# A graph layer ahead of two expert levels: routing steps moved between block products, weight work spread over blocks

## The chip, the core and the metric

The kernel runs on one core of a Trainium2 chip. The metric is the device time of one launch in microseconds. The core has TensorE (PE, its weight loads PEld), VectorE (DVE), ScalarE (ACT), GpSimd (POOL) and SyncE (SP); each works through its own instructions in order and waits on semaphores for the others. DMAs are issued by SP, ACT and POOL.

## What is computed

With x of 2048 x 256 and adj of 2048 x 2048, both float32, layernorm without parameters:

```python
n1 = layernorm(x)
dis = (adj.sum(1) + 1e-8) ** -0.5
x1 = x + (dis[:, None] * adj * dis[None, :]) @ n1 @ W.T + b
xr = layernorm(x1)
h0 = moe_level(xr, Wr0, W1_0, b1_0, W2_0, b2_0)   # 4 experts
h1 = moe_level(h0, Wr1, W1_1, b1_1, W2_1, b2_1)   # 8 experts
out = x1 + h1
```

An expert level takes a softmax over the experts for each row, lets the two most probable experts see the row (the others see zeros), applies relu(row W1 + b1) W2 + b2 with 1024 hidden units for every expert, and sums the results weighted by the probabilities.

## The kernel before

The kernel is written with hand-placed semaphores: each engine has one program, and the order of its lines is the order of the work. Matrices are split into a high and a low float16 part, and a product is the sum of three float16 products.

A front loads adj row block by row block, scales and transposes it into `R` (16 blocks of 128 columns, high and low, slots 0 to 7 of 8192 elements), and makes u = layernorm(x) W.T, kept as `v`. Then comes the **graph stage**, which the change is about: 16 row blocks in 4 groups of 4 (`GB`, `NG`), worked from the last group of block columns to the first. For block q = 4 g + b:

- TensorE computes the product, 48 matmuls into one of two PSUM buffers `Y` (`product`, L1325 to L1343); it waits until x1 of block q - 2 is made.
- GpSimd adds the bias to the block of x that SyncE has loaded (L874); SyncE loads it (L780) once the bias add of block q - 2 is done.
- VectorE makes x1 = product x scale + that sum, and its statistics (L1148 to L1155); GpSimd makes the reciprocal deviation `rstd` (L880); VectorE makes the normalised rows `xr` (L1162). SyncE stores x1 (L791).
- TensorE transposes xr (`route_t_pe`, L449), ScalarE copies it (`route_copy_act`, L457), TensorE makes the routing logits (`route_logits_pe`, L464).

Once per group of four blocks, a group later: VectorE's picks (`route_picks_dve`, L500 to L532, with ScalarE's exponential L485 in between) find the two best experts of each row; TensorE counts places, the position sums (`route_pos_pe`, L477 to L480); VectorE turns them into row numbers (`route_slots_dve`, L539 to L551). Each block's rows are packed as float16 high part (ScalarE, `pack_act`, L569), low part and id (VectorE, `pack_dve`, L576 and L578) into `rows`, one place for each b, and GpSimd sends them with two indirect DMAs a block, the scatters, into the arena of the first expert level (`scatter_pool`, L587).

Beside this each group prepares one expert's weights of the first level: SyncE loads two halves of 1 MB (`w_load`, L305 and L307), ScalarE squares them (`w_square`, L322), TensorE sums (`w_sum`, L332), VectorE makes the scale (`w_scale`, L345 to L352), ScalarE rounds the high part (`w_high`, L366), and VectorE splits off the low part (`w_low`, L373).

What sets the order before: `in_groups` runs a group body with flags `new` (this group's products) and `old` (the routing of the group before); the first two groups are written out, the others run in a loop on every engine. TensorE does transpose b - 1 and, one block later, logits right behind product b, and the position sums at b = 2. VectorE scales the weights at b = 0, splits both halves behind the rows of b = 0, does the picks at b = 1 and the row numbers at b = 2. ScalarE waits for the picks at b = 1, rounds both halves at b = 0, squares both at b = 3. SyncE issues both weight halves at b = 1, ahead of the x load of b = 2. GpSimd sends blocks 0 and 1 of the old group at b = 3 and blocks 2 and 3 at b = 0 of the next. `pack_act` and `route_slots_dve` wait until the scatters of the group before have left `rows` (L567, L548), since every group packs into the same place.

After the last group, the tail: the last routing, GpSimd's last scatters, the table of tiles (`table_dve`), pad rows, and then the first tile of the expert level, whose load waits for all scatters (`tile_load`, L664 and L665). The expert levels follow.

Of the kernel before, what the change touches and what calls it, by code (L numbers as in the profile page):

```python
# [18 lines left out]
P = 128  # L19
# [3 lines left out]
def bass_gnn_moe(nc, x, adj, gnn_W, gnn_b, Wr0, W1_0, b1_0, W2_0, b2_0, Wr1, W1_1, b1_1, W2_1, b2_1, out):  # L23
    T, D = x.shape
    NB = T // P
# [28 lines left out]
    with ctx:  # L54
# [96 lines left out]
        slot = [sb("slot0", [P, 1, GB, 2], I32), sb("slot1", [P, NG, GB, 2], I32)]  # L151
# [382 lines left out]
        def route_slots_dve(dve, l, g):  # L534
# [18 lines left out]
        def rows_of(l, q, b):  # L553

            return rows[:, b] if l == 0 or q < NB + GB else rows_1[:, (q - NB) // GB - 1, b]

        def slots_of(l, g):
            return slot[l][:, g - NG if l else 0]
# [175 lines left out]
        def _(sp):  # L734
# [33 lines left out]
            def group_gnn(g, new, old):  # L768
# [4 lines left out]
                for b in range(GB):  # L773
# [19 lines left out]
            in_groups(sp, group_gnn, 2)  # L793
# [39 lines left out]
        def _(pool):  # L833
# [32 lines left out]
            def group_gnn(g, new, old):  # L866
                for b in range(GB):
# [21 lines left out]
            in_groups(pool, group_gnn, 2)  # L889
# [56 lines left out]
        def _(act):  # L946
# [37 lines left out]
            def group(l):  # L984
                def body(g, new, old):
                    G = g + NG * l
                    for b in range(GB):
                        q = G * GB + b
                        if old and not new and b == 0:
                            route_copy_act(act, q - 1, GB - 1)  # L990
                            route_exp_act(act, l, G - 1)
                        if old:
                            pack_act(act, l, q - GB, b)
                        if old and new and b == 0:
                            route_copy_act(act, q - 1, GB - 1)
                        if old and new and b == 1:
                            route_exp_act(act, l, G - 1)
                        if new and b:
                            route_copy_act(act, q - 1, b - 1)
                        if l == 0 and new and old and b == 0:  # L1000
                            w_high(act, *turn_gnn(g - 1))
                        if l == 0 and new and b == GB - 1:
                            w_square(act, *turn_gnn(g))
                return body

            in_groups(act, group(0), 2)
# [40 lines left out]
            in_groups(act, group(1), NG)  # L1047
# [8 lines left out]
        def _(dve):  # L1056
# [73 lines left out]
            def group_gnn(g, new, old):  # L1130
                for b in range(GB):
                    q, h = g * GB + b, b % 2
                    if old and not new and b == GB - 1:
                        w_scale(dve, "gnn", *turn_gnn(g - 1))
                    if old and not new and b == 0:
                        route_picks_dve(dve, 0, g - 1, NB - GB * g)
                    if old:
# [362 lines left out]
```

## Time and profile before

| | |
|---|---|
| median of 3 runs | 882.27 us (881.7 to 884.43) |
| the profiled execution | 888.55 us |
| its span in the trace | 886.7 us |
| granted TensorE clock over the span | 0.883 |
| PE busy | 700.3 us (79%) |
| DVE, ACT, POOL busy | 510.6, 439.8, 296.3 us |

All positions in the trace are microseconds from the start of the span. The graph stage runs from 107.10 (first product) to 232.21 (end of the last product), the tail from there to 265.16 (first matmul of the expert level). A row of a timeline gives start, duration, engine, line, operation and tiles, and in brackets the idle time of the engine before it with what ended it. A matmul starts every 0.11 us at full clock and lasts longer, so the place of a product is best read from where the next instruction starts. Tile names in the trace are those of the memory that is used: the x block is `yout`, x1 too, and the bias sum is `xT`.

### The profile page before, as it was taken

The page shows a single profiled execution, that of the slowest core. Times are in us where ns is not written, and L with a number is a line of the kernel's source. Part 1 is how long each engine was busy: PE and PEld are TensorE (multiplying, and loading weights), DVE is VectorE, ACT ScalarE, POOL GpSimd, SP SyncE. Part 2 cuts the span into 40 slices and gives each one's busy share as a digit, 9 for nine tenths or more (in the row PEclk, how much of TensorE's full clock was granted, in tenths as well). Part 3 has the DMA queues.
Part 4 walks back from the last instruction along what each step waited for, and adds up shares of the span by engine and source line. Part 5 has one row for each costly group of instructions (what it writes and reads, how often), then busy time and mean ns, then how long its engine had stood idle before and what let it go on. Part 6 is the DMA issues. An engine that isn't in the chain of part 4 may idle for free. (4 is left out here: it accounts for less than half of the span.)

```text
span 886.7 us, 21286 instructions
## 1 busy us (share of the span) xinstructions
PE 700.3 (79%) x5784; PEld 597.0 (67%) x5785; DVE 510.6 (58%) x1263; ACT 439.8 (50%) x740; POOL 296.3 (33%) x429
## 2 busy tenths in 40 slices
PE   5676598967509999999999586049999999999951
PEld 4555487857408787778888364038878888888840
DVE  4899846555464667776455377516764444444418
ACT  5888615414316777775544032138774444555410
POOL 4555211444441234443222125603442222222210
PEclk9989899879659999999999755569999999999985
DMA  9766155345135344432211412544422222122426
GB/s 271 224 210 212 24 162 158 87 149 172 59 110 135 92 142 137 115 115 49 47 47 38 179 61 76 182 128 130 122 67 49 52 55 47 47 49 52 138 73 237
DMA packets 107381, 99.75 MB, mean 112 GB/s; under 512 B 67009, under 2 KB 93058, under 8 KB 105090
## 3 DMA queue, kind: packets, MB, share of 16 engines
q1 hardware_dynamic: 97618, 75.45, 30.0%
q0 software_dynamic: 7296, 19.97, 6.2%
q10 hardware_dynamic: 2416, 3.70, 1.5%
q8 instruction: 26, 0.43, 0.2%
q14 instruction: 25, 0.20, 0.1%
HBM read 60.25 MB, written 30.47 MB: 102 GB/s over the span
## 5 line engine op out<-in xcount | busy, mean ns | idle before, releaser
L1021 ACT ACTIVATE U<-Z,tprm 128x256 f32<-128x256 f32 x352 | 177.2, 557 | 188.7 <-PE Z L1398 150.5
L1396 PE MATMUL Z<-xT,R 128*128 128x256 f16 x704 | 194.8, 277 | 43.9 <-DMA xT<-arena 40.9
L913 POOL DMA_INDIRECT ys<-yout,yid x88 | 108.3, 1230 | 326.4 <-DVE yout L1182 296.2
L1410 PE MATMUL Y<-R,U 128*128 x704 | 192.0, 273 | 16.5 <-DVE yout L1182 16.5
L1397 PE MATMUL Z<-xT,R 128*128 128x256 f16 x704 | 194.6, 276 | 0.0
L1398 PE MATMUL Z<-xT,R 128*128 128x256 f16 x704 | 194.5, 276 | 0.0
L1411 PE MATMUL Y<-R,U 128*128 x704 | 192.0, 273 | 0.0
L1412 PE MATMUL Y<-R,rows 128*128 x704 | 191.9, 273 | 0.0
L1203 DVE TENSOR_TENSOR rows<-U 128x512 f16<-128x512 f32 x176 | 121.9, 693 | 121.1 <-ACT U L1027 118.1
L1396 PEld LDWEIGHTS Z<-xT,R 128*128 x704 | 71.0, 101 | 58.0 <-issue 49.1
L1201 DVE CAST U<-U 128x512 f16<-128x512 f32 x88 | 39.3, 446 | 88.2 <-ACT U L1021 88.2
L1410 PEld LDWEIGHTS Y<-R,U 128*128 128x128 f16 x704 | 68.9, 98 | 28.8 <-issue 21.0
L1340 PE MATMUL Y<-U,R 128*128 128x256 f16 x256 | 74.5, 291 | 3.8 <-DVE U L1126 3.8
L1398 PEld LDWEIGHTS Z<-xT,R 128*128 x704 | 69.8, 99 | 9.0
L1397 PEld LDWEIGHTS Z<-xT,R 128*128 x704 | 69.8, 99 | 8.3
L1341 PE MATMUL Y<-U,R 128*128 128x256 f16 x256 | 74.4, 291 | 0.0
L1411 PEld LDWEIGHTS Y<-R,U 128*128 128x128 f16 x704 | 68.9, 98 | 8.3
L1342 PE MATMUL Y<-U,R 128*128 128x256 f16 x256 | 74.3, 290 | 0.0
L1412 PEld LDWEIGHTS Y<-R,rows 128*128 128x128 f16 x704 | 68.9, 98 | 7.7
L366 ACT ACTIVATE R<-stage,wscl 128x2048 f32 (+1 forms) x24 | 47.6, 1999 | 44.3 <-DVE wscl L352 34.6
L587 POOL DMA_INDIRECT arena<-rows,slot x40 | 45.4, 1134 | 51.1 <-DVE rows L578 38.7
L457 ACT ACTIVATE xT<-PX 128x256 f32<-128x256 f32 x32 | 12.2, 382 | 95.0 <-PE PX L449 95.0
(225 smaller groups left out, 1106.6 us busy)
## 6 DMA issues: line engine op xcount, KB each, us to landing
stage<-in_L_ffn_W_dram SPq DMA_DIRECT2D x24, 1024.0 KB, 5.9
stage<-in_adj_dram SPq DMA_DIRECT2D x8, 1024.0 KB, 6.4
U<-in_adj_dram SPq DMA_DIRECT2D x8, 1024.0 KB, 5.3
R<-ys SPq DMA_DIRECT2D x16, 512.0 KB, 6.9
yout<-in_x_dram SPq DMA_DIRECT2D x32, 128.0 KB, 2.9
pad_rows<-zeros SPq DMA_DIRECT2D x8, 256.0 KB, 5.5
x_dram<-yout SPq DMA_DIRECT2D x16, 128.0 KB, 2.5
R<-x_dram SPq DMA_DIRECT2D x1, 2048.0 KB, 10.3
```

The costliest lines, as they stand in the source:

```text
L913: pool.indirect_dma_start(ys[l], bass.IndirectOffsetOnAxis(ap=yid[:, h, i:i + 1], axis=0), yout[:, h, i, :], None).then_inc(y_sent[h], 16)
L1021: act.activation(hid[:, c, :], Z[:, c, :], ACT.Relu, bias=tprm[:, h, 2 + c:3 + c], scale=tprm[:, h, 0:1]).then_inc(hid_made, 1)
L1203: dve.tensor_tensor(hid_lo[:, h, 2 * q:2 * q + 2, :], hid[:, 2 * q:2 * q + 2, :], hid_hi[:, h, 2 * q:2 * q + 2, :], ALU.subtract).then_inc ...
L1340: pe.matmul(Y[:, b % 2, :], hi, v[:, j, 0, :], start=(j == 0), stop=False)
L1341: pe.matmul(Y[:, b % 2, :], hi, v[:, j, 1, :], start=False, stop=False)
L1342: ins = pe.matmul(Y[:, b % 2, :], lo, v[:, j, 0, :], start=False, stop=(j == NB - 1))
L1396: pe.matmul(Z[:, c, :], hi, xT[:, h, k, :], start=(k == 0), stop=False)
L1397: pe.matmul(Z[:, c, :], hi, xT[:, h, KD + k, :], start=False, stop=False)
L1398: ins = pe.matmul(Z[:, c, :], lo, xT[:, h, k, :], start=False, stop=(k == KD - 1))
L1410: pe.matmul(Y[:, i, :], hid_hi[:, h, c, block], hi, start=(c == 0), stop=False)
L1411: pe.matmul(Y[:, i, :], hid_hi[:, h, c, block], lo, start=False, stop=False)
L1412: ins = pe.matmul(Y[:, i, :], hid_lo[:, h, c, block], hi, start=False, stop=(c == FC - 1))
```

## The change

The group bodies of the graph stage are written anew on each engine; those of the second level keep their order under the name `group_mid`.

- TensorE: the transpose of block q - 2 and the logits of block q - 3 stand behind product q; the position sums stand at b = 3, the weight sums stay at b = 0.
- VectorE: x1 and its statistics come first, then the pack of the old block, then the normalised rows; weight scale and the split of the first half at b = 0, of the second half at b = 1, picks at b = 2, row numbers at b = 3.
- ScalarE: rounding of one half at b = 0 and one at b = 1; exponential at b = 2; squares of one half at b = 2 and one at b = 3.
- SyncE: the first weight half at b = 1, the second at b = 2; two blocks of pad rows in each of the four groups.
- GpSimd: one block's scatters per block, behind the `rstd` of that block.
- Rows of groups 1 to 3 are packed into slots 4, 3 and 2 of `R`, whose block columns the products have used; `pack_act` waits for those products in place of the scatters, and row numbers have a place for each group.
- SyncE, GpSimd, ScalarE and VectorE have all four groups written out; TensorE still has two in a loop.

```diff
-        slot = [sb("slot0", [P, 1, GB, 2], I32), sb("slot1", [P, NG, GB, 2], I32)]
+        slot = [sb(f"slot{l}", [P, NG, GB, 2], I32) for l in range(2)]
...
-            for b in range(GB):
-                if l == 0 and some(2 * 16 * g):
-                    dve.wait_ge(rows_sent[b], 2 * 16 * g)
...
+            G = q // GB - NG * l
+            if l == 0 and G > 0:
+                return R[:, (NG + 1 - G) * WSLOT:(NG + 2 - G) * WSLOT][:, b * 2 * RW:(b + 1) * 2 * RW].rearrange("p (r w) -> p r w", r=2)
...
-            elif some((q - b) * 8):
-                act.wait_ge(rows_sent[b], (q - b) * 8)
+            elif q >= GB:
+                act.wait_ge(graph_summed, q - b + GB)
...
-                    if b == 1:
-                        w_load(sp, *turn_gnn(g))
-                    if isinstance(g, int):
-                        store_pad_rows(EM // 2 * g + b)
+                    if b == 1 or b == 2:
+                        w_load(sp, *turn_gnn(g), ms=(b - 1,))
+                    if b >= 2:
+                        store_pad_rows(2 * g + b - 2)
...
-            in_groups(sp, group_gnn, 2)
+            in_groups(sp, group_gnn, NG)
...
-                    if old and b == GB - 1:
-                        for b2 in range(2):
-                            scatter_pool(pool, 0, g - 1, q - b - GB + b2, b2)
                     if new:
                         pool.wait_ge(var_made, NB + q + 1)
...
-                    if b == 0 and (not isinstance(g, int) or g >= 2):
-
-                        for b2 in range(2, GB):
-                            scatter_pool(pool, 0, g - 2, g * GB - 2 * GB + b2, b2)
+                    if old and b == GB - 1:
+                        scatter_pool(pool, 0, g - 1, q - b - GB, 0)
+                    if g >= 2 and b < GB - 1:
+                        scatter_pool(pool, 0, g - 2, (g - 2) * GB + b + 1, b + 1)
                 if not new:
-                    for b2 in range(2, GB):
+                    for b2 in range(1, GB):
                         scatter_pool(pool, 0, g - 1, g * GB - GB + b2, b2)
...
+            def group_gnn(g, new, old):
+                for b in range(GB):
+                    q = g * GB + b
+                    if not new and b == 2:
+                        route_exp_act(act, 0, g - 1)
+                    if not new and b < 2:
+                        route_copy_act(act, q - 2, b)
+                    if old:
+                        pack_act(act, 0, q - GB, b)
+                    if new and q >= 2:
+                        route_copy_act(act, q - 2, b)
+                    if old and new and b == 2:
+                        route_exp_act(act, 0, g - 1)
+                    if old and new and b < 2:
+                        w_high(act, *turn_gnn(g - 1), ms=(b,))
+                    if new and b >= 2:
+                        w_square(act, *turn_gnn(g), ms=(b - 2,))
...
-                    if old and not new and b == GB - 1:
-                        w_scale(dve, "gnn", *turn_gnn(g - 1))
-                    if old and not new and b == 0:
-                        route_picks_dve(dve, 0, g - 1, NB - GB * g)
-                    if old:
-                        pack_dve(dve, 0, q - GB, b, (NB - GB + GB + b) - GB * g)
-                    if old and new and b == 0:
-                        w_scale(dve, "gnn", *turn_gnn(g - 1))
                     if new:
                         dve.wait_ge(graph_summed, q + 1)
...
+                    if not new and b == 2:
+                        route_picks_dve(dve, 0, g - 1, NB - GB * g)
+                    if old:
+                        pack_dve(dve, 0, q - GB, b, (NB - GB + GB + b) - GB * g)
+                    if new:
                         dve.wait_ge(rstd_made, NB + q + 1)
...
-                    if old and new and b == 1:
+                    if old and b == (0 if new else 3):
+                        w_scale(dve, "gnn", *turn_gnn(g - 1))
+                    if old and new and b < 2:
+                        w_low(dve, *turn_gnn(g - 1), ms=(b,))
+                    if old and new and b == 2:
                         route_picks_dve(dve, 0, g - 1, NB - GB * g)
-                    if old and b == (2 if new else 0):
+                    if old and b == (3 if new else 2):
                         route_slots_dve(dve, 0, g - 1)
-                    if old and new and b == 0:
-                        w_low(dve, *turn_gnn(g - 1))
...
+            def group_gnn(g, new, old):
+                for b in range(GB):
+                    q = g * GB + b
+                    if new:
+                        product(g, b)
+                    if old and new and b == 0:
+                        w_sum(pe, "gnn", *turn_gnn(g - 1))
+                    if (new or b < 2) and (old or b >= 2):
+                        route_t_pe(pe, q - 2, (b - 2) % GB)
+                    if (new or b < 3) and (old or b >= 3):
+                        route_logits_pe(pe, 0, g if b == 3 else g - 1, q - 3, (b - 3) % GB)
+                    if old and b == (3 if new else 2):
+                        route_pos_pe(pe, 0, g - 1)
+                    if not new and b == 3:
+                        w_sum(pe, "gnn", *turn_gnn(g - 1))
```

## Rows read from the trace of the kernel before

**Rows 1.** Windows, groups 1 to 3: stretch, length, busy us (x instructions), PEclk, DMA, GB/s.

```profile
132.83:163.84 31.01, 27.09 (x237) 23.30 (x237) 19.24 (x61) 11.69 (x16) 5.61 (x9) 0.89 0.48 136
163.84:198.46 34.62, 27.32 (x236) 23.69 (x236) 19.76 (x62) 11.98 (x16) 16.36 (x18) 0.85 0.39 127
198.46:232.21 33.75, 26.72 (x232) 23.17 (x232) 19.94 (x61) 11.82 (x15) 14.83 (x17) 0.85 0.38 124
```

**Rows 2.** Timeline of TensorE: products, transposes and position sums in groups 0 and 1.

```profile
120.70 0.27 PE L1340 MATMUL Y<-U,R 128*128 128x256 f16 x1
...
125.94 0.38 PE L449 MATMUL PX<-ident,xr 128*128 128x128 f32 x2
...
126.52 0.27 PE L1340 MATMUL Y<-U,R 128*128 128x256 f16 x1
...
132.19 0.44 PE L449 MATMUL PX<-ident,xr 128*128 128x128 f32 x2 [0.26 <-DVE xr L1162]
...
150.00 0.27 PE L1342 MATMUL Y<-U,R 128*128 128x256 f16 x1
...
154.94 0.19 PE L477 MATMUL Z<-tot,ones 128*128 128x4 f16 x1 [2.61 <-DVE disp L529]
...
155.34 0.37 PE L1340 MATMUL Y<-U,R 128*128 128x256 f16 x1
...
163.25 0.38 PE L449 MATMUL PX<-ident,xr 128*128 128x128 f32 x2
```

**Rows 3.** Timeline of VectorE in group 1 and at product 7's end.

```profile
138.60 0.16 DVE L345 TENSOR_SCALAR wnorm<-PT 128x2 f32<-128x2 f32 x1 [0.31 <-PE PT L332]
...
142.88 4.60 DVE L373 SCALAR_TENSOR_TENSOR R<-stage,wscl,R 128x2048 f16<-128x2048 f32 x2
147.40 0.73 DVE L576 SCALAR_TENSOR_TENSOR rows<-xr,lv,rows 128x512 f16<-128x512 f32 x1
...
148.13 0.47 DVE L1148 SCALAR_TENSOR_TENSOR yout<-Y,gscale,xT 128x256 f32<-128x256 f32 x1
...
150.22 0.41 DVE L1162 TENSOR_SCALAR xr<-yout,mv,rstd 128x256 f32<-128x256 f32 x1 [0.66 <-POOL rstd L880]
150.54 0.17 DVE L500 TENSOR_REDUCE rs<-Z 128x4 f32<-128x16 f32 x1
...
154.71 0.17 DVE L529 TENSOR_TENSOR disp<-rt 128x16 f16<-128x16 f32 x1
...
163.55 0.48 DVE L1148 SCALAR_TENSOR_TENSOR yout<-Y,gscale,xT 128x256 f32<-128x256 f32 x1 [0.54 <-PE Y L1342]
```

**Rows 4.** Timeline of ScalarE: rounding of both weight halves in group 1.

```profile
140.02 3.90 ACT L366 ACTIVATE R<-stage,wscl 128x2048 f16<-128x2048 f32 x2 [0.76 <-DVE wscl L352]
```

**Rows 5.** L587, all scatters of the stage (ns min/median/max), and one beside VectorE's split.

```profile
L587 POOL DMA_INDIRECT arena<-rows,slot x32: 956/962/2521, 163.3 to 256.1; - x32
...
176.17 1.97 POOL L587 DMA_INDIRECT arena<-rows,slot  x1 [0.30 <-issue]
```

**Rows 6.** L305's landings; first weight halves on SyncE; bias adds that wait for x.

```profile
DMA to landing us min/median/max: 4.9/5.7/5.9
...
145.28 0.38 SPq L305 DMA_DIRECT2D stage<-in_L_ffn_W_dram  x1
...
157.64 0.72 POOL L874 TENSOR_TENSOR xT<-yout,bB 128x256 f32<-128x256 f32 x1 [7.46 <-DMA yout<-in_x_dram]
...
177.51 0.40 SPq L305 DMA_DIRECT2D stage<-in_L_ffn_W_dram  x1
...
187.38 0.73 POOL L874 TENSOR_TENSOR xT<-yout,bB 128x256 f32<-128x256 f32 x1 [2.60 <-DMA yout<-in_x_dram]
```

**Rows 7.** Timeline of the tail: GpSimd's last eight scatters (first, last), then SyncE's tile load.

```profile
246.75 1.45 POOL L587 DMA_INDIRECT arena<-rows,slot  x1 [6.08 <-DVE rows L578]
...
256.09 2.52 POOL L587 DMA_INDIRECT arena<-rows,slot  x1 [0.30 <-DVE prm L438]
...
261.09 0.43 SPq L664 DMA_DIRECT2D xid<-arena  x1
```

More of the change, by code:

```diff
@@ L1006, in _, with group_mid @@
-            in_groups(act, group(0), 2)
+            def group_mid(g, new, old):
+                G = g + NG
+                for b in range(GB):
+                    q = G * GB + b
+                    if old and not new and b == 0:
+                        route_copy_act(act, q - 1, GB - 1)
+                        route_exp_act(act, 1, G - 1)
+                    if old:
+                        pack_act(act, 1, q - GB, b)
+                    if old and new and b == 0:
+                        route_copy_act(act, q - 1, GB - 1)
+                    if old and new and b == 1:
+                        route_exp_act(act, 1, G - 1)
+                    if new and b:
+                        route_copy_act(act, q - 1, b - 1)
@@ L1007, in _ @@
+            in_groups(act, group_gnn, NG)
             pads(act, 0, range(1, EXPERTS[0], 2))
@@ L1046, in _ @@
             results_done(0)
-            in_groups(act, group(1), NG)
+            in_groups(act, group_mid, NG)
             pads(act, 1, range(1, EXPERTS[1], 2))
@@ L1162, in group_gnn @@
                         dve.tensor_scalar(xr[:, b, :], xn[:, h, :], mv[:, h, 0:1], rstd[:, h:h + 1], ALU.subtract, ALU.mult).then_inc(xr_made, 1)
[L1163 removed]
+                    if old and b == (0 if new else 3):
[3 more added lines that the diff above has]
+                    if old and new and b == 2:
                         route_picks_dve(dve, 0, g - 1, NB - GB * g)
[L1165 removed]
+                    if old and b == (3 if new else 2):
                         route_slots_dve(dve, 0, g - 1)
[L1167 to L1170 removed]
+            in_groups(dve, group_gnn, NG)
             table_dve(dve, 0)
@@ new lines, in group_gnn @@
+            def group_gnn(g, new, old):
+                for b in range(GB):
+                    q = g * GB + b
+                    if new:
+                        product(g, b)
+                    if old and new and b == 0:
+                        w_sum(pe, "gnn", *turn_gnn(g - 1))
[7 more added lines that the diff above has]
+                        w_sum(pe, "gnn", *turn_gnn(g - 1))
@@ new lines, in group_mid @@
+            def group_mid(g, new, old):
+                G = g + NG
+                if new:
+                    if g == 0:
+                        pe.wait_ge(cb_loaded, 2 * GB * 16)
+                    pe.wait_ge(coef_kept, 1)
+                for b in range(GB):
+                    q = G * GB + b
+                    if new:
+                        pe.wait_ge(xr_made, q - 1)
+                        pe.matmul(Y[:, b % 2, :], cT_all[CW * b:CW * (b + 1), g * P:(g + 1) * P], CB[CW * b:CW * (b + 1), :], start=True, stop=True).then_inc(corr_made, 1)
+                    if b == 0 and old:
+                        route_t_pe(pe, q - 1, GB - 1)
+                        route_logits_pe(pe, 1, G - 1, q - 2, GB - 2)
+                        if not new:
+                            route_logits_pe(pe, 1, G - 1, q - 1, GB - 1)
+                    if b == 1:
+                        if new:
+                            route_t_pe(pe, q - 1, 0)
+                        if new and old:
+                            route_logits_pe(pe, 1, G - 1, q - 2, GB - 1)
+                    if b >= 2 and new:
+                        route_t_pe(pe, q - 1, b - 1)
+                        route_logits_pe(pe, 1, G, q - 2, b - 2)
+                    if b == 2 and old:
+                        route_pos_pe(pe, 1, G - 1)
@@ L1380, in count @@
                 pe.matmul(p_cnt[:, 0:EXPERTS[l]], ones16[:, :], tot[:, 0:EXPERTS[l]], start=True, stop=True).then_inc(counts_made, 1)
-            in_groups(pe, group(0), 2)
+            in_groups(pe, group_gnn, 2)
             count(0)
@@ L1460, in _ @@
             peaks_pe(pe, 2, 2)
-            in_groups(pe, group(1), NG)
+            in_groups(pe, group_mid, NG)
             count(1)
```

61 lines of the change are left out of this document (4 added, 57 removed).

## The prediction, made before the changed kernel ran

> **What bounds the kernel now.** I read the profile by stage first: the windows of the three later groups of the graph stage [rows 1], to see how long a group of four block products lasts and at which clock. Then TensorE in order of time [rows 2], for what stands between the products. Then the chains that feed it: VectorE, ScalarE and the one scatter beside a weight split [rows 3 to 5], the loads on SyncE's queue [rows 6], and the end of the stage [rows 7]. The reader is to see three things.
>
> First, a product is cheap and the gaps are not. At full clock a product takes 120.70 to 125.94 = 5.24 us, a transpose with its logits 125.94 to 126.52 = 0.58 us [rows 2]. Four of each, 0.4 us of position sums and 0.4 us of weight sums make some 24 us, but the groups last 31.0, 34.6 and 33.8 us [rows 1]. Between the third and fourth product of group 1, TensorE goes from its last matmul at 150.00 to the next product at 155.34 [rows 2]: it waits for a transpose (VectorE's normalised rows), then 2.61 us for VectorE's picks. After that idling the next product takes 155.34 to 163.25 = 7.91 us, 2.67 more than its neighbours, and the granted clock of these windows is 0.85 to 0.89: part of that product ran at the lower of the two levels, 1.2 instead of 2.4 GHz.
>
> Second, VectorE is late because its work of a group is serial and is put first: two weight splits of 4.60 us together stand in front of the next block's rows, and the x block that this needs lies in SyncE's queue behind both 1 MB weight halves. In group 2 the first half is issued at 177.51 and the bias add that needs the x block starts at 187.38, after 9.87 us; in group 1 it is 145.28 to 157.64, 12.36 us, with pad rows in between [rows 6].
>
> Third, what ends the stage is not TensorE: after the last picks, GpSimd issues eight scatters from 246.75 to 256.09 + 2.52 = 258.61, having idled 6.08 us before them, and the first tile's load follows at 261.09 [rows 7]. Everything behind that load is untouched, so I forecast when these scatters end.
>
> **The change part by part.** Time is counted from E, the end of a group's first product; the chain is mostly VectorE's.
>
> *Group 0.* TensorE has one transpose with logits fewer ahead of product 4 (0.58) and no longer waits for rows 3 (126.52 + 5.24 = 131.76 to 132.19, 0.43) [rows 2]. Product 4 starts at 132.83 - 1.01 = 131.82, so E = 137.06 in group 1.
>
> *Block 0 of a group.* x1 starts 0.30 after E (163.25 to 163.55); x1 with its statistics takes 148.13 to 150.22 less the wait of 0.66 for GpSimd's rstd, 1.43 [rows 2, 3]. The pack of the old rows (147.40 to 148.13, 0.73) now fills that wait, then the normalised rows take 0.41: together 2.57, at E + 2.87. Weight scale, with the hand-over to ScalarE, is 138.60 to 140.02 = 1.42, to 4.3 [rows 3, 4]. ScalarE's rounding of the first half is 3.90 / 2 = 1.95, to 6.25; the split of that half 4.60 / 2 = 2.30, to 8.55 [rows 3, 4]. VectorE now waits out the 1.95, which it used for other work before. The second half's rounding runs beside the next block's rows.
>
> *Block 1.* 2.57 for the rows, to 11.1, and the second split 2.30, to 13.4. Product 2's end, E + 12, is no later.
>
> *Block 2.* Here is the wait that the change adds. SyncE issues the first weight half only when the first split is done, E + 8.6, and the x load of this block stands behind that wait, in the program and in the queue. The store of x1 and the second half come after it, so only 1 MB is ahead. A first half lands in 4.9 to 5.9 us, median 5.7 [rows 6]; the x block is an eighth of its size, and I take 6.0 for both: landed at 14.6, bias add 0.72, x1 at 15.4. VectorE has stood ready since 13.4: 2.0 us idle. The ends of this unknown: nothing (below that VectorE is the limit), and the 12.36 us of group 1, 6.4 more than I take. The nearest row is the 5.7, with the same 1 MB and nothing ahead. Then 2.57, to 18.0, and the picks, 150.54 to 154.88 = 4.34 [rows 3], to 22.3; position sums 0.06 + 0.40; the next group's first product starts at E + 22.8. TensorE had finished product 3 near E + 17.9 and idles about 4.5 us, as it did in group 1 before; so I charge the next product 7.91 (bounds 5.24 and 7.91). The transposes themselves no longer wait: two products back, their rows exist.
>
> *What costs nothing.* The two moved products of slack cover transposes and logits as long as the rows of two blocks ago are ready; without that cover each is 0.58. Packing on ScalarE loses its wait for the scatters, and rows in places of their own wait only for products long past; cover gone, about VectorE's 0.73 a pack. The scatters are spread, two DMAs a block, on GpSimd behind the rstd of that block and ahead of the next bias add; 1.33 each (246.75 to 256.09 is seven of them) fits in a block. The pad rows, two per group instead of eight in the first two groups, move behind the x load that matters. ScalarE's weight square of the next half is behind its exponential, and is read only a group later. The third groups of ScalarE, VectorE, GpSimd and SyncE become straight code; I take their steps from group 1, which is straight code already.
>
> *Sum.* A group takes 22.8 + 7.9 = 30.7 us from product to product, group 1 with its fast first product 22.8 + 5.2 = 28.0. Product 8 starts at 137.06 + 22.8 = 159.9, product 12 at 190.6, and the picks of group 2 end at 190.6 + 7.9 + 22.3 = 220.8. In the tail: 0.25, the last rows 2.57, the row numbers 1.0 (an estimate: four dependent steps spaced as in the picks), so GpSimd may start at 224.6. Six of group 2's eight scatters now stand there as well, with the two ahead of them 8 x 1.33 = 10.7, while group 3's picks pass beside them (two packs and the 4.34 of the picks are over well before); then group 3's eight take what they took before, 11.86 with the weight split beside the last. End: 247.2 against 258.61, 11.4 us earlier. By place: 1.0 us in group 0, 3.0 in group 1 (28.0 for 31.0), 3.9 in group 2 (30.7 for 34.6), and 3.5 in group 3 and the tail, where the last picks no longer stand behind a late last product.
>
> The profiled execution took 888.55 us with a span of 886.7; the sum gives 877. The median of the runs shown, 882.27, is 0.7% lower, and the same 11 us taken off gives **871 us**. This main case by itself spans 867 to 877: 1 us less or 1.5 more a group for the landing, 2.7 less for each of two slow products, and VectorE's steps slower by 0.5 in places.
>
> **Rivals.** *The wait for x is covered and the clock holds (faster still).* If the x block lands by E + 13, group 1 saves 2.0. In groups 2 and 3 GpSimd limits it: rstd at 10.6, a scatter 0.96 (the median), the next beside the second split 1.97 [rows 5], bias add, x1 at 14.7: 0.7 each. With the shorter idling the two slow products may save 2.67 each, of which 1.35 is lost again, since GpSimd's bias add stands behind two scatters. In all 6 us: 865. For it: a first half has landed in 4.9 us. Against: that still is after E + 13.4.
> The Trainium skill (SBUF — State Buffer, "SBUF: two separate sides") makes the pair of SBUF ports that VectorE and GpSimd share an exclusive lock: the later instruction blocks until the earlier one is over, not at half speed. The trace agrees in that the scatter beside a split took 1.97 us; by the lock the second scatter would end at 14.4 and x1 start at 15.2, which speaks against putting the splits next to scatters in each block and makes this rival 866.
>
> *The x load is as late as before (slower).* Place: SyncE, block 2 of each group, behind the half of the weights. Price: at 12.36 us from issue to bias add, x1 starts at 21.7 instead of 15.4, picks, position sums and the next product with it, 6.3 us in each of three groups, 19 in all: 890. It decides from 3.8 us a group, a landing of 9.8 us; at the 9.87 of group 2 the kernel stays where it is, 882. For it: the same queue, the same order, scatters beside it. Against: in both rows two halves were ahead, not one.
>
> **How the numbers follow.** Main case 0.55, faster rival 0.17, x late enough to cancel the gain 0.10, late enough to lose 0.18. A measurement of this kernel can tell about 0.3%, 2.6 us, from no change. So faster 0.72, within 0.10, slower 0.18. The range, 862 to 886, holds the main case, the faster rival, the cancelled case and part of the slower one.
>
> **What would show it.** Right: first products of groups 1 to 3 about 28 to 31 us apart; VectorE idle some 2 us for GpSimd's bias add in block 2; TensorE waiting only for the picks, not for transposes; GpSimd without its 6 us of idling in the tail; the last scatter near 247. Wrong: a bias add over 9 us after its weight half; transposes that wait again; scatters that hold up the bias adds; a last scatter after 256.

## The result and the profile after

The changed kernel takes 879.21 us (median of 14 runs, 877.14 to 881.76) against 884.56 us (881.67 to 886.03) for the kernel before on the same chip: ratio 0.9946, 95% interval 0.9933 to 0.996. It is 0.54% faster where the forecast, 871 for 882.27, was 1.3%: the sign was right, the gain less than half.

The profiled execution after took 878.34 us, span 876.5. I count the stage from TensorE's first product to SyncE's first tile load: 253.39 - 105.89 = 147.50 us, before 261.09 - 107.10 = 153.99 (the load in [rows 7]). The first product begins at the lower clock level and took 6.70 to 8.18 us over the traces of this case, with the same code ahead of it in each, 7.30 here and 8.14 before: chance, as far as these traces show. Without it the stage fell from 145.85 to 140.20, by 5.65 us, close to what the medians show (5.35). The two profiled executions are 10.2 us apart; 6.49 of that is the stage with its first product, and the other 3.7 (1.2 ahead of the stage, 2.5 behind it) lie where the change left the order alone. The expectations below count the whole stage, to a point 0.1 to 0.2 us ahead of the tile load's row: 147.3 and 153.9. All line numbers below are those of the kernel in question. The windows of groups 1 and 2, in the columns of [rows 1]:

```profile
129.71:158.54 28.83, 24.60 (x237) 22.07 (x236) 17.44 (x52) 13.43 (x17) 5.75 (x8) 0.99 0.43 129
158.54:191.31 32.77, 25.95 (x234) 22.76 (x235) 18.94 (x61) 11.96 (x18) 17.03 (x17) 0.92 0.48 145
```

Group 1 went from 31.01 to 28.83 us (forecast 28.0), group 2 from 34.62 to 32.77 (forecast 30.7). The granted clock rose from 0.89 and 0.85 to 0.99 and 0.92. TensorE around the start of group 2, in order of time:

```profile
157.93 0.18 PE L477 MATMUL Z<-tot,ones 128*128 128x4 f16 x1 [3.26 <-DVE disp L529]
...
158.54 0.39 PE L1348 MATMUL Y<-U,R 128*128 128x256 f16 x1
...
165.13 0.50 PE L332 MATMUL PT<-wstat,ones 128*128 128x1 f32 x4
```

What TensorE waits for ahead of a group is the picks (disp, 3.26 us), no longer a transpose. The matmuls of product 8 come 0.21 us apart at first and 0.11 later, the lower of the two levels and then the higher: 158.54 to 165.13 = 6.59 us, product 12 took 7.26, where [rows 2] had 7.91. All other products behind the first take 5.24 us.

So a part of what fell is product time, and group windows do not show it well. Before, the last product of groups 1, 2 and 3 is the slow one (7.91, 7.44 and 7.42 us, 7.05 more than three at 5.24); after, it is the first of groups 2 and 3 (3.37 more than two at 5.24), and group 1 has none. In the changed kernel this excess does not even set x1, which waits in both blocks for GpSimd's bias add until after the product's end; the next rows show it for block 8. How much of the 5.65 us comes from the shorter products is not shown by itself.

Now VectorE, from the row numbers at 162.87 on; product 8 ends at 165.13:

```profile
162.87 0.25 DVE L548 TENSOR_REDUCE slot<-rt 128x4 int32<-128x16 f32 x2
167.44 0.48 DVE L1149 SCALAR_TENSOR_TENSOR yout<-Y,gscale,xT 128x256 f32<-128x256 f32 x1 [4.33 <-POOL xT L874]
...
168.80 0.74 DVE L576 SCALAR_TENSOR_TENSOR R<-xr,lv,R 128x512 f16<-128x512 f32 x1
169.46 0.16 DVE L578 COPY R<-ids 128x2 int32<-128x2 int32 x1
170.00 0.41 DVE L1168 TENSOR_SCALAR xr<-yout,mv,rstd 128x256 f32<-128x256 f32 x1 [0.39 <-POOL rstd L877]
...
173.97 2.35 DVE L373 SCALAR_TENSOR_TENSOR R<-stage,wscl,R 128x2048 f16<-128x2048 f32 x1 [2.14 <-ACT R L366]
...
179.11 2.35 DVE L373 SCALAR_TENSOR_TENSOR R<-stage,wscl,R 128x2048 f16<-128x2048 f32 x1
183.14 0.48 DVE L1149 SCALAR_TENSOR_TENSOR yout<-Y,gscale,xT 128x256 f32<-128x256 f32 x1 [1.68 <-issue]
```

x1 (L1149) does not start 0.30 us after the product but 2.31, and waits for GpSimd's bias add (in block 12, 0.69). The rows of block 0 take 167.44 to 170.41 = 2.97 us instead of 2.57. Before block 2, VectorE is idle 1.68 us. GpSimd says why:

```profile
160.77 0.99 POOL L877 TENSOR_TENSOR rstd<-vare,half 128x1 f32<-128x1 f32 x1 [1.61 <-DVE vare L1156]
164.11 1.21 POOL L587 DMA_INDIRECT arena<-rows,slot  x1 [2.36 <-DVE slot L548]
165.62 0.97 POOL L587 DMA_INDIRECT arena<-rows,slot  x1 [0.30 <-issue]
166.61 0.75 POOL L874 TENSOR_TENSOR xT<-yout,bB 128x256 f32<-128x256 f32 x1
168.96 1.01 POOL L877 TENSOR_TENSOR rstd<-vare,half 128x1 f32<-128x1 f32 x1 [1.60 <-DVE vare L1156]
...
178.94 1.17 POOL L587 DMA_INDIRECT arena<-rows,slot  x1 [0.19 <-issue]
180.41 1.88 POOL L587 DMA_INDIRECT arena<-rows,slot  x1 [0.30 <-issue]
182.32 0.73 POOL L874 TENSOR_TENSOR xT<-yout,bB 128x256 f32<-128x256 f32 x1
```

The scatters of old block 0 stand at b = 3, ahead of the next group's first bias add. They can't start before VectorE's row numbers (slot, 162.87), which are late in that block; so the bias add of block 8, whose x lands near 162.6 (the first experiment shows it), starts at 166.61. `rstd` (L877) takes 0.99 to 1.01 us where VectorE packs beside it. In block 2 the bias add (182.32) follows directly on a scatter of 1.88 us that runs beside the second split. In group 1, where no scatters stand on GpSimd yet, it does wait for the load:

```profile
144.44 0.38 SPq L305 DMA_DIRECT2D stage<-in_L_ffn_W_dram  x1
144.92 0.41 SPq L780 DMA_DIRECT2D yout<-in_x_dram  x1
...
149.86 0.72 POOL L874 TENSOR_TENSOR xT<-yout,bB 128x256 f32<-128x256 f32 x1 [3.08 <-DMA yout<-in_x_dram]
```

From the weight half's issue to the bias add, 5.4 us; 12.36 in [rows 6]. Last the tail, GpSimd and then SyncE:

```profile
222.56 0.72 POOL L874 TENSOR_TENSOR xT<-yout,bB 128x256 f32<-128x256 f32 x1 [2.38 <-DMA yout<-in_x_dram]
...
228.09 1.04 POOL L587 DMA_INDIRECT arena<-R,slot  x1 [2.18 <-DVE R L576]
...
250.19 0.96 POOL L587 DMA_INDIRECT arena<-R,slot  x1 [0.30 <-issue]
...
253.39 0.43 SPq L664 DMA_DIRECT2D xid<-arena  x1
```

Sixteen scatters run from 228.09 to 251.15; the 6.08 us of idling in [rows 7] is gone, as forecast.

### The profile page after: what moved, and what is told of

It is laid out like the page before. It is cut to its first block and busy times, and to the rows that moved or that the text cites. A ratio compares the mean times of both kernels' runs of the same rounds, so it can differ in the third digit from the quotient of the medians.

```text
span 876.5 us, 21074 instructions
## 1 busy us (share of the span) xinstructions
PE 689.5 (79%) x5784; PEld 590.7 (67%) x5785; DVE 508.2 (58%) x1263; ACT 439.0 (50%) x740; POOL 300.7 (34%) x429
## 5 line engine op out<-in xcount | busy, mean ns | idle before, releaser
L1348 PE MATMUL Y<-U,R 128*128 128x256 f16 x256 | 72.5, 283 | 4.3 <-DVE U L1135 3.8
L1349 PE MATMUL Y<-U,R 128*128 128x256 f16 x256 | 72.3, 283 | 0.0
L1350 PE MATMUL Y<-U,R 128*128 128x256 f16 x256 | 72.1, 282 | 0.0
L373 DVE SCALAR_TENSOR_TENSOR R<-stage,wscl,R 128x2048 f32 (+1 forms) x24 | 56.3, 2350 | 9.4 <-ACT R L366 6.4
L587 POOL DMA_INDIRECT arena<-R,slot x48 | 51.4, 1071 | 25.7 <-issue 11.3
```

The source lines that it names most:

```text
L1348: pe.matmul(Y[:, b % 2, :], hi, v[:, j, 0, :], start=(j == 0), stop=False)
L1349: pe.matmul(Y[:, b % 2, :], hi, v[:, j, 1, :], start=False, stop=False)
L1350: ins = pe.matmul(Y[:, b % 2, :], lo, v[:, j, 0, :], start=False, stop=(j == NB - 1))
```

## The experiments

My theory after this reading: two orders on the engines took back what the forecast had counted, the scatter ahead of the bias add and the pack beside `rstd` (Theory A). Against it stood the x loads behind the weight halves, and that a part of the change does nothing. Each run has one trace. All runs in one table; the stage stands there with and without its first product, and a saving or cost in the text is one of the stage without it. The kernel before was timed on the same chip as each.

Products 8 and 12 run partly at the lower level in the changed kernel and in every variant of it, and took 6.57 to 8.00 us, in no order with the gap ahead of them (8.00 behind a gap of 7.01 in e2, 6.72 behind one of 12.84 in e5). That too looks like chance, and where x1 follows its product directly it passes into the stage: savings that differ by less than about 1 us are not told apart.

| kernel | stage, us | without first product | median, us | ratio to before, 95% interval |
|---|---|---|---|---|
| before | 153.99 | 145.85 | 884.4 to 884.8 | |
| changed kernel | 147.50 | 140.20 | 879.21 | 0.9946 (0.9933 to 0.996) |
| e1_bias_first | 145.38 | 137.90 | 878.64 | 0.9936 (0.9921 to 0.9951) |
| e2_pack_first | 144.80 | 137.78 | 877.60 | 0.9925 (0.991 to 0.994) |
| e3_x_early | 148.05 | 139.87 | 879.63 | 0.9942 (0.9927 to 0.9957) |
| e4_all_three | 143.66 | 136.25 | 875.42 | 0.9899 (0.9882 to 0.9915) |
| e5_one_place | 159.68 | 152.24 | 892.80 | 1.0089 (1.0071 to 1.0107) |
| e6_t_one_late | 148.26 | 140.82 | 880.50 | 0.9951 (0.9933 to 0.9968) |
| e10_w_together | 157.28 | 150.23 | 890.25 | 1.0073 (1.005 to 1.0097) |
| e8_one_two | 142.82 | 135.62 | 875.96 | 0.9903 (0.9887 to 0.992) |
| e9_x_block2 | 141.96 | 135.26 | 874.74 | 0.9893 (0.9873 to 0.9913) |
| e11_bias2 | 141.51 | 134.51 | 875.31 | 0.9897 (0.9879 to 0.9914) |
| e12_low_block1 | 146.13 | 138.32 | 878.41 | 0.9925 (0.9907 to 0.9943) |

**The scatter behind the bias add (e1).**

```diff
+                    if g >= 2 and b == 0:
+                        scatter_pool(pool, 0, g - 2, (g - 2) * GB, 0)
                     if new:
                         pool.wait_ge(var_made, NB + q + 1)
...
-                    if old and b == GB - 1:
-                        scatter_pool(pool, 0, g - 1, q - b - GB, 0)
...
```

> GpSimd sends block 0 of the old group behind the first bias add of the next group instead of ahead of it; nothing else differs from the changed kernel. Theory A (the missing gain went to GpSimd's order: the scatter waits for the row numbers and the bias add stands behind it): product 8's x1 starts 0.3 us after its product instead of 2.3, product 12's 0.3 instead of 0.7, and the time from the first product to the first tile load falls from 147.5 to about 145 us. Theory B (what is missing is the x load behind the weight half, as a longer wait in block 2): the start of x1 in block 2 is set by the load and nothing is gained, 147 to 148 us. Theory C (VectorE's own serial work is longer than I counted): x1 starts earlier, but the picks end no earlier than before by more than 0.5 us.

Theory A: 2.3 us less, of which 0.65 is product 12 (6.61 us for 7.26). GpSimd at the same place, then VectorE:

```profile
162.59 0.74 POOL L874 TENSOR_TENSOR xT<-yout,bB 128x256 f32<-128x256 f32 x1 [0.72 <-DMA yout<-in_x_dram]
164.76 1.21 POOL L587 DMA_INDIRECT arena<-rows,slot  x1 [1.43 <-DVE slot L548]
...
165.73 0.48 DVE L1149 SCALAR_TENSOR_TENSOR yout<-Y,gscale,xT 128x256 f32<-128x256 f32 x1 [1.97 <-PE Y L1350]
```

The bias add starts ahead of the scatter, and x1 waits for the product (Y), as the forecast had it. The ratios of this kernel and the changed one overlap; it is the trace that shows the step.

**The pack away from `rstd` (e2).**

```diff
+                    if old and new and b in (0, 2, 3):
+                        pack_dve(dve, 0, q - GB, b, (NB - GB + GB + b) - GB * g)
                     if new:
                         dve.wait_ge(graph_summed, q + 1)
...
-                    if old:
+                    if old and not (new and b in (0, 2, 3)):
                         pack_dve(dve, 0, q - GB, b, (NB - GB + GB + b) - GB * g)
```

> VectorE packs the old rows ahead of x1 in blocks 0, 2 and 3, where it waits for x1 anyway, instead of beside GpSimd's rstd. Theory A (the pack beside it makes rstd take 1.0 us instead of 0.55, in every block): rstd takes 0.55 us in these blocks and 1.0 still in block 1; the rows follow x1's start by 2.5 instead of 3.0 us; first product to first tile load about 3 us shorter, 144.5. Theory B (rstd is long for another reason, such as the straight code): rstd stays at 1.0 and nothing is gained, or up to 1 us is lost.

Theory A: 2.4 us less, although product 12 took 8.00 us for 7.26. GpSimd's `rstd` and VectorE's rows of block 8:

```profile
166.84 0.48 DVE L1151 SCALAR_TENSOR_TENSOR yout<-Y,gscale,xT 128x256 f32<-128x256 f32 x1 [3.59 <-POOL xT L874]
...
168.35 0.57 POOL L877 TENSOR_TENSOR rstd<-vare,half 128x1 f32<-128x1 f32 x1 [1.60 <-DVE vare L1158]
...
168.95 0.41 DVE L1170 TENSOR_SCALAR xr<-yout,mv,rstd 128x256 f32<-128x256 f32 x1 [0.68 <-POOL rstd L877]
```

`rstd` is back at 0.57 us, the rows at 166.84 to 169.36 = 2.52. In block 1, where the pack stayed beside it, it still takes 0.99 to 1.01. The pack now lies in a wait that VectorE had anyway.

**The x loads of blocks 2 and 3 ahead of the first weight half (e3).** SyncE issues both at b = 1, as soon as the bias adds of two blocks before are done.

```diff
+                    if b < 2:
+                        load_x(b)
+                    if b == 1:
+                        load_x(2)
                     if b:
                         store_x1(g * GB + b - 1, g, b - 1)
+                    if b == 1:
+                        load_x(3)
```

> SyncE issues the x loads of blocks 2 and 3 ahead of the first weight half. Theory A (in groups 2 and 3 GpSimd's scatter beside the weight split, not the load, holds the bias add of block 2): VectorE's wait ahead of block 2 falls from 1.2 to near 0 in group 1 and stays at 1.7 in groups 2 and 3; block 3's x1 no longer waits for its load (0.8 us); first product to first tile load about 2 us shorter, 145.5. Theory B (the load is what holds block 2 in all three groups, as the prediction had it): 1.2 to 2 us in each group, 143 or less.

Theory A in its place and a miss in its size: 0.3 us less where 1.8 were expected. In group 1 VectorE no longer waits ahead of block 2. Rows of VectorE and GpSimd in group 2 say where the gain went:

```profile
182.80 0.48 DVE L1156 SCALAR_TENSOR_TENSOR yout<-Y,gscale,xT 128x256 f32<-128x256 f32 x1 [1.67 <-POOL xT L881]
...
187.37 0.72 DVE L514 TENSOR_TENSOR rt<-coef,p 128x16 f32<-128x16 f32 x1
...
187.96 0.74 POOL L881 TENSOR_TENSOR xT<-yout,bB 128x256 f32<-128x256 f32 x1
...
188.16 0.58 DVE L516 TENSOR_TENSOR rt<-rt,rank_e 128x16 f32<-128x16 f32 x1
```

Block 2's x1 still waits 1.67 us for GpSimd: in groups 2 and 3 the scatter holds the bias add, not the load. And the bias add of block 3, no longer waiting for its load, falls beside the picks: two of their steps take 0.72 and 0.58 us for 0.17, the picks 5.30 us for 4.35. (The first of the two begins 0.59 us ahead of the bias add's row, so these rows alone don't prove it; but the picks of groups 2 and 3 take 5.3 in the three kernels with this bias add beside them, e3, e4 and e10, and 4.35 in e1, e2, e8, e9 and e11, where it is elsewhere.) Product 12, at 7.99 us for 7.26, took a further part.

**All three edits together (e4).**

> The three edits together: bias add first, pack first, x loads early. Theory A: the gains add but for what GpSimd's scatter beside the split still holds in block 2: first product to first tile load 139 to 141 us instead of 147.5, and a ratio to the kernel before of 0.985 to 0.988. Theory C (VectorE's serial work or the scatters of the tail set the stage): less than half of that, above 144 us.

4.0 us less, between the two theories; the picks again took 5.3 us.

**Undone: rows in places of their own (e5).**

```diff
-            if l == 0 and G > 0:
-                return R[:, (NG + 1 - G) * WSLOT:(NG + 2 - G) * WSLOT][:, b * 2 * RW:(b + 1) * 2 * RW].rearrange("p (r w) -> p r w", r=2)
-            return rows[:, b] if G == 0 else rows_1[:, G - 1, b]
+            return rows[:, b] if l == 0 or G == 0 else rows_1[:, G - 1, b]
...
-            elif q >= GB:
-                act.wait_ge(graph_summed, q - b + GB)
+            elif some((q - b) * 8):
+                act.wait_ge(rows_sent[b], (q - b) * 8)
```

> Undoes one part: the packed rows of all groups go into the one tile of before, and ScalarE's pack waits again for the scatters of the group before; row numbers keep a place for each group. Stage means first product to first tile load; it is 147.3 us in the changed kernel, 153.9 before. Theory P (own places are needed since the scatters are now spread over the next group): blocks 2 and 3 of a group are packed only when scatters that were issued a block before have landed, VectorE's pack and with it the picks come 2 to 4 us later in groups 2 and 3, stage 151 to 156, ratio to before 0.999 to 1.003. Rival Q (the places hide nothing, the scatters have always landed): stage 147 to 148, ratio 0.994 to 0.996.

Theory P in kind, and more than it said: 12.0 us more. ScalarE's pack, VectorE's behind it, and a pack in the tail:

```profile
190.29 0.72 ACT L567 ACTIVATE rows<-xr,lv 128x512 f16<-128x512 f32 x1 [11.40 <-issue]
...
191.04 0.75 DVE L574 SCALAR_TENSOR_TENSOR rows<-xr,lv,rows 128x512 f16<-128x512 f32 x1 [4.23 <-ACT rows L567]
...
246.39 0.72 ACT L567 ACTIVATE rows<-xr,lv 128x512 f16<-128x512 f32 x1 [0.45 <-DMA arena<-rows,slot]
```

The pack of block 2 comes 4.23 us late in group 2 and delays the rows, and with them the picks; group 2 lasts 37.31 us. For this pack the trace names no releaser (issue); for that of the tail it names the landing of scatters (DMA arena<-rows,slot), the wait that the edit put back.

**Undone: transposes two products late (e6).** Back to one, with ScalarE's copies.

```diff
-                    if (new or b < 2) and (old or b >= 2):
-                        route_t_pe(pe, q - 2, (b - 2) % GB)
+                    if (new or b < 1) and (old or b >= 1):
+                        route_t_pe(pe, q - 1, (b - 1) % GB)
```

> Undoes one part: transposes of normalised rows stand one product behind again (and ScalarE's copies with them), not two; logits stay three products behind. Theory P (when a product ends, the rows of the block one product back do not exist yet in blocks whose rows come late): TensorE waits for rows once or twice a group, but only in time that it would otherwise have waited for picks, since VectorE is later still: stage 147 to 149, ratio 0.994 to 0.997. Rival Q (the two products are where the gain comes from): TensorE starts each next product 1 to 3 us later in each group, stage 151 to 156, ratio 0.999 or more.

Theory P: 0.6 us more, the ratio 0.9951 for 0.9946. The transposes from 125 to 195 (idle us of TensorE ahead of them, times) do wait again:

```profile
  DVE xr L1168: 3.0, 3
```

but it is time that the picks cost anyway: groups 1 and 2 last 28.79 and 32.67 us.

**Undone: weight work spread (e10).** Both halves loaded at b = 1, rounded and split at b = 0, squared at b = 3.

```diff
-                    if b == 1 or b == 2:
-                        w_load(sp, *turn_gnn(g), ms=(b - 1,))
+                    if b == 1:
+                        w_load(sp, *turn_gnn(g))
...
-                    if old and new and b < 2:
-                        w_low(dve, *turn_gnn(g - 1), ms=(b,))
+                    if old and new and b == 0:
+                        w_low(dve, *turn_gnn(g - 1))
```

> Undoes one part: both weight halves are loaded at block 1, ahead of the x block of block 2, rounded and split at block 0 and squared at block 3, as before; all else as changed. Theory P (the x load behind both halves now stands ahead of the picks): from the issue of the first half to the bias add it takes 10 to 12.4 us instead of 6, from E + 11, so x1 of block 2 at E + 21 to 23 instead of E + 15.5, picks and next product 5 to 7 us later in each of three groups; stage 160 to 167, ratio 1.008 to 1.016. Rival Q (VectorE's sum of work sets the group wherever the pieces stand): stage 147 to 150, ratio 0.994 to 0.998.

Theory P again, below its numbers: 10.0 us more where 13 to 20 were expected. SyncE, GpSimd and VectorE in block 2 of group 2:

```profile
180.25 0.38 SPq L305 DMA_DIRECT2D stage<-in_L_ffn_W_dram  x1
182.51 0.38 SPq L307 DMA_DIRECT2D stage<-in_L_ffn_W_dram  x1
182.99 0.52 SPq L780 DMA_DIRECT2D yout<-in_x_dram  x1
...
189.54 0.72 POOL L874 TENSOR_TENSOR xT<-yout,bB 128x256 f32<-128x256 f32 x1 [2.04 <-DMA yout<-in_x_dram]
...
190.35 0.48 DVE L1149 SCALAR_TENSOR_TENSOR yout<-Y,gscale,xT 128x256 f32<-128x256 f32 x1 [5.02 <-POOL xT L874]
```

With both halves ahead of it the x load takes 180.25 to 189.54 = 9.29 us from the first half to the bias add, and x1 waits 5.02, where it waited 1.68. This is the late x load of my slower rival, made on purpose, but not alone: with both splits in block 0 the x1 of block 1 follows that of block 0 by 11.05 us instead of 8.80, and the picks take 5.3. What the load costs by itself is not shown. Only one half stands ahead of x in the change, and so that rival did not come.

**The first two without the x loads (e8).**

> The changed kernel with two edits together: the scatters of block 0 behind the next group's first bias add, and VectorE's pack ahead of x1 in blocks 0, 2 and 3. The x loads keep their place. Theory A (the two stand on one chain one after the other, and the early x loads cost what they gain since the bias add of block 3 then falls beside the picks, which took 5.3 us there instead of 4.35): the savings add up, stage 147.3 - 2.1 - 2.7 = 142.5, ratio 0.987 to 0.990. Theory B (the early x loads carried a part of what the three edits gave together): stage 144 to 145, ratio 0.990 to 0.9925.

Stage 142.82, Theory A: the savings of the first two add up, 4.6 us for 2.3 + 2.4; the ratio, 0.9903, lies at the edge between the two theories. Groups 1 and 2 (columns as above), and the last scatter:

```profile
130.61:158.78 28.17, 24.57 (x236) 22.01 (x236) 19.05 (x53) 13.46 (x17) 4.85 (x7) 1.00 0.43 132
158.78:188.94 30.16, 26.22 (x234) 22.83 (x235) 20.98 (x63) 11.93 (x18) 15.49 (x17) 0.90 0.53 157
```

```profile
246.52 0.96 POOL L587 DMA_INDIRECT arena<-R,slot  x1 [0.30 <-issue]
```

Against all three edits together (e4) the medians, 875.96 and 875.42, can't say whether the x loads cost or gain; the traces put it at 0.6 us of cost.

**The x load of block 2 alone moved ahead (e9)**, on top of the first two edits (`load_x(2)` at b = 1, block 3's at its old place).

> The two edits of the run before (stage 142.6 us) and the x load of block 2 alone ahead of the first weight half; the x load of block 3 keeps its place, so that its bias add does not fall beside the picks. Theory A (the x load is what block 2 waits for in group 1 alone; in groups 2 and 3 the bias add stands behind GpSimd's scatter beside the second split): group 1 shorter by 1.2 us, groups 2 and 3 as they were, picks 4.35 us; stage 141.4, ratio 0.986 to 0.9895. Theory B (block 2 waits for the load in every group): shorter by 1.2 to 1.7 in each, stage 138 to 139, ratio 0.984 to 0.986.

0.4 us less: Theory A in its place, group 1 alone (27.79 us for 28.17; group 2 30.31 for 30.16), but a third of its size, since the pack had been moved into the same wait. It has the lowest median of all, 874.74.

**Bias add of block 2 ahead of the scatters (e11).** On GpSimd, the scatters of old blocks 2 and 3 move behind the `rstd` of block 2.

```diff
-                    if g >= 2 and b < GB - 1:
-                        scatter_pool(pool, 0, g - 2, (g - 2) * GB + b + 1, b + 1)
+                    if g >= 2 and b == 0:
+                        scatter_pool(pool, 0, g - 2, (g - 2) * GB + 1, 1)
+                    if g >= 2 and b == 2:
+                        scatter_pool(pool, 0, g - 2, (g - 2) * GB + 2, 2)
+                        scatter_pool(pool, 0, g - 2, (g - 2) * GB + 3, 3)
```

> As the run before it, with GpSimd's bias add of block 2 behind the rstd of block 1 and the four scatters of old blocks 2 and 3 behind the rstd of block 2. Theory A (block 2's x1 waits for a scatter in groups 2 and 3): x1 of block 2 right behind the second split, the split 2.3 us without a scatter beside it, groups 2 and 3 shorter by 1.4 each; stage 138.6, ratio 0.983 to 0.987. Theory B (four scatters beside the picks slow them, or the bias add of block 3 now stands behind them and x1 of block 3 is late): stage 141 to 143, ratio 0.986 to 0.990.

The mechanism is Theory A's, the size is not: 0.75 us less than the run before it, where I expected 2.8. The stage lies in Theory B's range, but the picks take 4.35 us as before. Product 12 took 0.51 us longer than in the run before it. GpSimd and VectorE:

```profile
175.63 0.71 POOL L879 TENSOR_TENSOR xT<-yout,bB 128x256 f32<-128x256 f32 x1
...
175.68 0.81 DVE L1178 TENSOR_SCALAR xr<-yout,mv,rstd 128x256 f32<-128x256 f32 x1 [0.39 <-POOL rstd L884]
...
178.67 0.74 DVE L576 SCALAR_TENSOR_TENSOR R<-xr,lv,R 128x512 f16<-128x512 f32 x1
...
179.41 0.47 DVE L1159 SCALAR_TENSOR_TENSOR yout<-Y,gscale,xT 128x256 f32<-128x256 f32 x1
```

x1 of block 2 now follows the pack without a wait. But the pack had been moved into that very wait, which I had counted as 1.4 us still; and the bias add beside the rows holds them, 0.81 us for 0.41.

**Both splits in block 1 (e12).**

```diff
-                    if old and new and b < 2:
-                        w_low(dve, *turn_gnn(g - 1), ms=(b,))
+                    if old and new and b == 1:
+                        w_low(dve, *turn_gnn(g - 1))
```

and VectorE's pack of block 1 ahead of its x1 too.

> As the run before it, with both weight splits on VectorE behind the rows of block 1 (the first was in block 0, where VectorE waited 2.1 us for ScalarE's rounding) and the pack of block 1 ahead of its x1 too. Theory A (VectorE's chain sets the group, its wait for the rounding included): x1 of block 1 at the end of its product, 0.5 us less in its rows, groups shorter by 1.5 to 2.5 each; stage 131 to 134, ratio 0.976 to 0.981. Theory B (with that wait gone the end of block 1's product sets it): 0.5 us or less a group, stage 137 to 138, ratio 0.982 to 0.986.

Neither theory: 3.8 us more than the run before it. ScalarE, then VectorE:

```profile
172.21 2.00 ACT L366 ACTIVATE R<-stage,wscl 128x2048 f16<-128x2048 f32 x1 [3.85 <-DVE wscl L352]
174.11 0.71 ACT L569 ACTIVATE R<-xr,lv 128x512 f16<-128x512 f32 x1
...
174.85 0.75 DVE L576 SCALAR_TENSOR_TENSOR R<-xr,lv,R 128x512 f16<-128x512 f32 x1 [2.68 <-ACT R L569]
```

VectorE's pack waits 2.68 us for ScalarE's, which stands behind the rounding that I had wanted to step around: the same wait in another place. x1 of block 2 comes 16.24 us after that of block 0, 14.64 in the run before it. What the split order alone would do wasn't tried.

## Why the prediction had the sign and not the size

The sum said that the last scatter ends 247.2 - 107.10 = 140.1 us after the first product; it ended 251.15 - 105.89 = 145.26 after it, 5.2 later, and 6.25 earlier than before (258.61 - 107.10 = 151.51). Place by place against the forecast: group 0 0.9 earlier (the first product 0.84); group 1 0.8 later; group 2 3.4 later in its chain and 1.3 earlier by its first product; group 3 the same with 1.4 and 0.65; from the last picks to the first scatter 2.0 later; the scatters 0.5 longer. Of the signs that it named for being wrong one came, scatters that hold up the bias adds; of those for being right, group 2 (32.77 us, for at most 31) and the last scatter (251.15 for 247) did not.

- **"The scatters are spread ... 1.33 each ... fits in a block", and "x1 starts 0.30 after E": the step that failed.** I priced the scatters' own 1.33 us and not what they wait for. The first of them waits for the row numbers, and the bias add of the next group's first block is queued behind it: 2.0 us in group 2, 0.4 in group 3. e1 shows it, by removing the order and with it the wait. The faster rival had the bias add behind two scatters, but at 1.35 us, again by their length.
- **Rows 2.57 us with the pack hidden in the `rstd` wait: failed in size.** The pack did go there, but the engine it waits for slowed: 2.97, in each of three blocks of a group. e2 has 2.5 again in the blocks where the pack is elsewhere, and 2.96 still in block 1. The Trainium skill (SBUF — State Buffer, "SBUF: two separate sides") calls the port pair of VectorE and GpSimd an exclusive lock, in which, for a VectorE instruction with two SBUF inputs against a GpSimd one that reads SBUF, the later of the two blocks until the first is over. The trace agrees: the id copy behind the pack starts at 169.46, and 169.46 + 0.55, the undisturbed `rstd`, is 170.01, where it ended at 168.96 + 1.01 = 169.97. I had cited this rule for a scatter beside a split and not applied it to the pack that I laid beside `rstd` myself.
- **x landing 6.0 us, VectorE 2.0 idle: right in group 1** (5.4, and 1.18 idle), wrong in its cause in groups 2 and 3, where a scatter ends last. e3, e9 and e11 say so.
- **Slow product 7.91: too high**, 6.59 and 7.26, a part of the faster rival. That was luck: over the other kernels it was 6.57 to 8.00, and shorter idling, the rival's condition, did not shorten it (7.50 behind a gap of 4.77 in e11). The slower rival did not come; e10, where x1 waited 5.02, lost more than the whole gain, though two halves stood ahead there and other work had moved too.
- **Rows in places of their own don't wait: right; "cover gone, about VectorE's 0.73 a pack": too low.** Without own places (e5) a pack waits 4.2 us, and the picks with it.
- **Transposes no longer wait: right**, and by themselves worth about 0.6 us in the traces (e6); the two ratios overlap.
- **Position sums**, 0.46 from the picks to the next product, took 0.66 and 0.93. The tail's 2.0 has x1 of the last block 0.83 late, for its bias add waited for the load until 222.56, and 0.8 from row numbers to the scatter. Neither was tried by itself.
- **The basis.** I read the terms from an execution of 888.55 us, 4.0 above the median before, and took the gain off a median; its first product, 8.14, was among the longest of all traces (6.70 to 8.18).

With the two failed steps mended (e8) the last scatter ends 246.52 + 0.96 - 106.89 = 140.6 after the first product, where the sum had 140.1, and groups 1 and 2 last 28.17 and 30.16 (28.0 and 30.7). That is less good than it looks: its first product was 0.94 us shorter than the sum's and products 8 and 12 were together 1.8 us shorter (6.86 and 7.14 for twice 7.91), so the other terms are still 3.3 us over. The largest of them is the tail, where 6.0 us pass from the last picks to the first scatter instead of 3.8; there too the last bias add waits for its load, until 219.33. e8, e9, e11 and e4 beat both kernels, at ratios of 0.989 to 0.990; their intervals overlap, so which is best stays open.

The two undone parts also say that the change is one piece: own places are worth 12.0 us in it and the spread weights 10.0, more than the 5.65 that all of it gained. Leaving out either makes the kernel slower than before. My reading is that each is needed by the order that the rest sets up; for own places e5 shows the wait, but neither part was tried alone on the kernel before.

## What to carry to other kernels

When work is moved to "between" other work on an engine, price its wait and not its length: list what the moved instruction waits for, and who is queued behind it. Filling a wait with work is free only if the engine that is waited for does not share something with the one that is filled; take the duration from a row where both run together. And a saving moved into a wait can't be taken again by removing the wait.

## What the hardware showed that I had not expected

Small VectorE and GpSimd instructions hold each other too, not only the long splits: `rstd` 0.55 to 1.01 us beside a pack, steps of the picks 0.17 to 0.72 and 0.58 beside a bias add, the normalised rows 0.41 to 0.81 beside one. A second scatter beside a split took 1.88 us for 0.96. The trace before had such rows too, and I passed over them: normalised rows of 0.81 us at 142.15 beside a bias add at 142.08, and in group 3 a step of the picks of 0.70 at 221.64 beside one at 221.59.
